# Softmax sums applied once per tile, fillers in the first units, weight rounding on GpSimd, and a new order in units 12 to 15

## The edit

The reciprocals of the row sums are no longer multiplied into each unit's scores. The exponentials' sums are kept per tile (sums0). Once per tile VectorE takes 32 reciprocals per row, GpSimd spreads them over 16 columns a head, TensorE turns them, ScalarE copies them back over the same buffer, and VectorE multiplies the tile's accumulated output by them before it is rounded. The high halves of the quantised weights are rounded by GpSimd instead of ScalarE, and the last low half moves from VectorE to GpSimd. The filler matmuls (warm_up) go from 2 to 3, 4 and 2 at three places in the first units. Scores of units 8 to 15 are computed 128 columns wide, a unit in one bank, three banks in turn. Some steps of units 12 to 15 and just behind them (values of unit 13, statistics, layer norm, the low halves of V0) stand at other places.

```diff
 SBUFS = 4
-NORM_DVE = (FIRST1 - 2,)
 PARTS = 4
...
 WARM = 10
-WARM_RAMP = 2
+WARM_AT = {1: 4, 2: 2}
 X_PARTS = 2
...
 WF_AT = {8: 0, 9: 1, 10: 2, 11: 3}
-WF_HI_AT = {10: 0, 11: 1, 12: 2, 13: 3}
 SPLIT1 = 2
...
         QB, QTB, OB, OUTB = 2, 3, 6, 7
+        RB = 3
+        turned_recs = spread[:].rearrange("p h g d -> p (h g d)")
...
         def score_bank(n, half):
+            if NKV <= n < FIRST1:
+                return banks[(n - NKV) % 3]
             return banks[(2 * (n % 2) if n < FIRST1 else 0) + half]
+        def score_cols(n, h):
+            w = width(n)
+            at = h * P if NKV <= n < FIRST1 else (h % 2) * S
+            return slice(at, at + w)
...
         x_lo, wf_hi, wf_lo = sem("x_lo"), sem("wf_hi"), sem("wf_lo")
-        wf_lo_dve = sem("wf_lo_dve")
         w0_loaded = [sem(f"w0_loaded{i}") for i in range(len(W0_LOADS))]
...
                 last = nc.vector.tensor_tensor_reduce(
-                    out=scores_sb[:, i, h, 0:w], in0=score_bank(n, half)[:, (h % 2) * S:(h % 2) * S + w], in1=table,
+                    out=scores_sb[:, i, h, 0:w], in0=score_bank(n, half)[:, score_cols(n, h)], in1=table,
                     scale=scale, scalar=CEILING, op0=ALU.add, op1=ALU.min, accum_out=rowmin[:, i, h:h + 1])
...
                 row = scores_sb[:, i, h, 0:width(n)]
+                total = sums0[:, n // NKV, h, n % NKV:n % NKV + 1] if n < FIRST1 else rowsum[:, i, h:h + 1]
                 last = nc.scalar.activation(row, row, ACT.Exp, bias=rowmin[:, i, h:h + 1], scale=-1.0,
-                                            accum_out=rowsum[:, i, h:h + 1])
+                                            accum_out=total)
             last.then_inc(exp_done, 1)
...
         def unit_norm(pool, n, heads=range(GRP)):
-            hold(pool, rec_ready, n + 1)
+            hold(pool, rec_ready, n - FIRST1 + 1)
             view, scale = norm_views(n, heads)
...
-            v.wait_ge(rec_ready, n + 1 if n < UNITS - 1 else n + 2)
+            v.wait_ge(rec_ready, NKV + 1)
             view, scale = norm_views(n, heads)
...
             p = parts_before(n) + part
-            if n in NORM_DVE:
-                pe.wait_ge(norm_done_dve, NORM_DVE.index(n) + 1)
+            if n < FIRST1:
+                pe.wait_ge(exp_done, 2 * n + 2)
             else:
-                pe.wait_ge(norm_done, n + 1 - sum(m < n for m in NORM_DVE))
+                pe.wait_ge(norm_done, n - FIRST1 + 1)
                 if n == UNITS - 1:
-                    pe.wait_ge(norm_done_dve, len(NORM_DVE) + 1)
+                    pe.wait_ge(norm_done_dve, 1)
             if p == parts_before(FIRST1) - 1:
-                pe.wait_ge(scores_read, 2 * (FIRST1 - 2) + 1)
+                pe.wait_ge(scores_read, 2 * (FIRST1 - 2) + 2)
             elif p >= len(TURN):
...
+        def row_recs(v, j):
+            v.wait_ge(exp_done, 2 * NKV * (j + 1))
+            if j:
+                v.wait_ge(spread_ready, j)
+            nc.vector.reciprocal(recs0[:], sums0[:, j]).then_inc(recs_ready, 1)
+        def spread_recs(pool, j):
+            if j:
+                pool.wait_ge(scaled, j)
+            hold(pool, recs_ready, j + 1)
+            nc.gpsimd.tensor_copy(spread[:], recs0[:].unsqueeze(3).broadcast_to([P, GRP, NKV, HD0])
+                                  ).then_inc(spread_ready, 1)
+        def turn_recs(pe, j):
+            pe.wait_ge(spread_ready, j + 1)
+            if j == 0:
+                pe.wait_ge(scores_read, 2 * NKV)
+            else:
+                pe.wait_ge(recs_taken, j)
+            for h in range(GRP):
+                last = nc.tensor.transpose(banks[RB][:, h * P:(h + 1) * P],
+                                           spread[:, h].rearrange("p g d -> p (g d)"), ident)
+            last.then_inc(recs_full, 1)
+        def take_recs(act, j):
+            act.wait_ge(recs_full, j + 1)
+            nc.scalar.activation(turned_recs, banks[RB][:], ACT.Copy).then_inc(recs_taken, 1)
+        def scale_out(v, j):
+            v.wait_ge(recs_taken, j + 1)
+            v.wait_ge(pv_done, (j + 1) * NKV)
+            nc.vector.tensor_tensor(turn_bank(j)[:], turn_bank(j)[:], turned_recs, ALU.mult).then_inc(scaled, 1)
         def out_hi(act, k):
-            act.wait_ge(pv_done, (k + 1) * NKV if k < TILES else FIRST1 + k - TILES + 1)
+            if k < TILES:
+                act.wait_ge(scaled, k + 1)
+            else:
+                act.wait_ge(pv_done, FIRST1 + k - TILES + 1)
             if k >= 2:
...
-        def wf_split_hi(act, i):
-            act.wait_ge(dequantized, i + 1)
-            nc.scalar.activation(Wh[1][:, i, :], qv[:, i, :].bitcast(F32), ACT.Copy).then_inc(wf_hi, 1)
+        def wf_split_hi(pool, i):
+            hold(pool, dequantized, i + 1)
+            nc.gpsimd.tensor_copy(Wh[1][:, i, :], qv[:, i, :].bitcast(F32)).then_inc(wf_hi, 1)
...
-        WO0_HI_AT = {1: 2, 3: 3}
-        WO0_LO_AT = {2: 1, 4: 2, 6: 3}
-        T_OUT, T_OUT_LO, T_WO, T_SUM, T_STATS, T_APPLY, T_X1 = 9, 10, 10, 12, 12, 13, 14
+        T_RECS = (6, FIRST1 - 2)
+        T_OUT, T_OUT_LO, T_WO, T_SUM, T_APPLY, T_X1 = 9, 10, 10, 12, 14, 14
...
             wo0_split_hi(pool, 1)
-            unit_norm(pool, 0)
             wo0_split_lo(pool, 0)
-            for n in range(FIRST1):
-                if n == T_APPLY:
-                    hold(pool, consts_set, 3)
-                    norm_rstd(pool, LN["attn0", 0])
-                if n + 1 < FIRST1 and n + 1 not in NORM_DVE:
-                    unit_norm(pool, n + 1)
-                if n in WO0_HI_AT:
-                    wo0_split_hi(pool, WO0_HI_AT[n])
-                if n in WO0_LO_AT:
-                    wo0_split_lo(pool, WO0_LO_AT[n])
-                if n in WF_HI_AT and WF_HI_AT[n] < KC - 1:
-                    wf_split_lo(pool, WF_HI_AT[n])
-                if n == 7:
-                    add_bias(pool, 0, 0)
+            wo0_split_lo(pool, 1)
+            for k in (2, 3):
+                wo0_split_hi(pool, k)
+                wo0_split_lo(pool, k)
+            add_bias(pool, 0, 0)
+            spread_recs(pool, 0)
+            for k in range(KC):
+                wf_split_hi(pool, k)
+                wf_split_lo(pool, k)
+            hold(pool, consts_set, 3)
+            norm_rstd(pool, LN["attn0", 0])
+            spread_recs(pool, 1)
             add_bias(pool, 0, 1)
...
             add_bias(pool, 1, 0)
+            norm_rstd(pool, LN["ffn0", 0])
             chunk_lo("V0")
-            norm_rstd(pool, LN["ffn0", 0])
             chunk_lo("V1")
...
             unit_exp(act, 1, 0)
+            part_hi(act, 0)
             unit_exp(act, 1, 1)
-            for n in range(FIRST1):
+            part_hi(act, 1)
+            unit_exp(act, 2, 0)
+            unit_exp(act, 2, 1)
+            for n in range(1, FIRST1):
                 parts = list(range(parts_before(n), parts_before(n + 1)))
...
                 part_hi(act, parts[-1])
+                if n == NKV:
+                    take_recs(act, 0)
                 if n == T_OUT:
                     out_hi(act, 0)
-                if n in WF_HI_AT:
-                    wf_split_hi(act, WF_HI_AT[n])
...
-            chunk_hi("V0")
+            take_recs(act, 1)
+            chunk_hi("V0", range(2))
             out_hi(act, 1)
+            chunk_hi("V0", range(2, KC))
             chunk_hi("V1", range(3))
...
             unit_min(v, 1, 0)
-            unit_rec(v, 0)
             bank = a_wait_hi("vt")
...
             unit_min(v, 1, 1)
+            part_lo(v, 0)
             unit_min(v, 2, 0)
             for n in range(FIRST1):
+                if n == FIRST1 - 3:
+                    part_lo(v, parts_before(n) - 1)
                 if n + 2 < FIRST1:
                     unit_min(v, n + 2, 1)
-                if n + 1 < FIRST1:
-                    unit_rec(v, n + 1)
-                if n == T_STATS + 1:
+                if n == FIRST1 - 3:
+                    norm_stats(v, LN["attn0", 0])
+                if n == 0:
+                    part_lo(v, 1)
+                if n == T_RECS[0]:
+                    row_recs(v, 0)
+                if n == T_RECS[1]:
+                    row_recs(v, 1)
+                if n == FIRST1 - 3:
                     norm_moments(v, LN["attn0", 0])
-                if n == FIRST1 - 3:
-                    part_lo(v, parts_before(n) - 1)
-                if n + 1 in NORM_DVE:
-                    unit_norm_dve(v, n + 1)
-                if n == FIRST1 - 2:
-                    v.wait_ge(wf_hi, KC)
-                    nc.vector.tensor_tensor(Wl[1][:, KC - 1, :], qv[:, KC - 1, :].bitcast(F32),
-                                            Wh[1][:, KC - 1, :].bitcast(F32), ALU.subtract).then_inc(wf_lo_dve, 1)
                 if n == FIRST1 - 1:
                     x_turn_lo(v, X1_TURN[0])
-                if n and n != FIRST1 - 3:
+                if n > 1 and n != FIRST1 - 3:
                     part_lo(v, parts_before(n) - 1)
+                if n == T_OUT:
```

(57 more changed lines are left out.)

## The computation

```python
x = L0_attn_x                                  # (4, 256, 512)
x = layernorm(x + attn0(x))                    # 32 heads of 16, 8 KV heads, causal softmax, biases, Wo
x = layernorm(x + x @ dequantized(q_scales, q_vals).T + bias)   # codes - 128, times a scale per block of 32
x = layernorm(x + attn1(x))                    # 32 heads of 128, 8 KV heads, w_qkv, w_o, sqrt-distance bias
x = layernorm(x + x @ tiled(kernel))           # int8 codes, 64 distinct rows repeated 8 times

# attn0
scores = einsum('bhqd,bhkd->bhqk', q, k) / sqrt(16)
p = softmax(where(causal, scores, -1e9), axis=-1)
out = einsum('bhqk,bhkd->bhqd', p, v)          # then @ Wo + bo
```

## The kernel as it stood

| | |
|---|---|
| time, median of 3 runs | 197.07 us (195.97 to 206.78) |
| the profiled execution's own time | 196.13 us |
| its span, slowest core | 194.3 us (cores 191.7 to 194.3) |
| granted TensorE clock, by core | 0.979 to 0.993 |
| PE busy | 174.6 us (90%) |
| DVE busy | 159.0 us (82%) |
| ACT busy | 138.3 us (71%) |
| POOL busy | 108.8 us (56%) |

### Its profile

The page is one execution under the profiler, slowest core; times in us unless marked ns, Lnnn a source line. Parts: engine busy times, 40 slices in busy tenths (PEclk is TensorE's granted clock), DMA queues, the critical chain, the costliest instruction groups (busy, mean ns, idle before and its releaser), DMA issues. The chain is left out here.

```text
span 194.3 us, 3330 instructions; the slowest of 8 cores (191.7 to 194.3 us)
## 1 busy us (share of the span) xinstructions
PE 174.6 (90%) x1011; PEld 146.9 (76%) x1011; DVE 159.0 (82%) x416; ACT 138.3 (71%) x370; POOL 108.8 (56%) x84
## 2 busy tenths in 40 slices
PE   7599769999998897999998998999999999989950
PEld 5399658888875784887897987887888788866830
DVE  6365799988899899677699659999898999887373
ACT  6366899999999745455854676997888888973200
POOL 8155598989377743642370307395949394934001
PEclk9979999999999999999999999999999999999995
DMA  5991789999930006375546600847576736000001
GB/s 74 270 349 47 163 226 244 229 317 322 352 150 0 3 0 216 93 226 180 192 189 216 221 0 0 244 192 241 191 263 194 260 150 216 3 2 2 0 0 54
DMA packets 6721, 30.57 MB, mean 157 GB/s; under 512 B 944, under 2 KB 1968, under 8 KB 3760
## 3 DMA queue, kind: packets, MB, share of 16 engines
q1 hardware_dynamic: 6272, 29.90, 47.7%
q10 hardware_dynamic: 432, 0.46, 1.4%
HBM read 27.74 MB, written 0.26 MB: 144 GB/s over the span
## 5 line engine op out<-in xcount | busy, mean ns | idle before, releaser
L383 POOL TENSOR_TENSOR scores_sb<-scores_sb,rowrec 128x1024 f32<-128x1024 f32 (+1 forms) x23 | 38.8, 1687 | 38.6 <-DVE rowrec L373 29.6
L366 ACT ACTIVATE scores_sb<-scores_sb,rowmin 128x256 f32<-128x256 f32 (+1 forms) x96 | 44.6, 472 | 7.8 <-DVE rowmin L356 7.6
L560 DVE TENSOR_TENSOR Wl<-raw,Wh 128x512 fp32r<-128x512 f32 x54 | 48.7, 932 | 0.0
L567 POOL TENSOR_TENSOR Wl<-raw,Wh 128x512 fp32r<-128x512 f32 x26 | 39.0, 1512 | 13.4 <-ACT Wh L553 13.4
L553 ACT ACTIVATE Wh<-raw 128x512 fp32r<-128x512 f32 x80 | 44.8, 626 | 1.9 <-PE bank L1237 1.8
L356 DVE CUSTOM_DVE_ANT_0 scores_sb<-bank,tables 128x256 f32<-128x256 f32 (+1 forms) x96 | 31.8, 374 | 3.1 <-PE bank L1201 1.5
L428 DVE TENSOR_TENSOR PTl<-bank,PTh 128x512 fp32r<-128x512 f32 x40 | 26.7, 683 | 1.1 <-ACT PTh L424 0.9
L416 PE MATMUL bank<-first,scores_sb 128*128 128x128 f32 x160 | 23.1, 275 | 2.6 <-POOL scores_sb L383 2.4
L424 ACT ACTIVATE PTh<-bank 128x512 fp32r<-128x512 f32 x40 | 23.1, 595 | 3.3 <-PE bank L416 3.1
L416 PEld LDWEIGHTS bank<-first,scores_sb 128*128 128x128 f32 x160 | 18.3, 141 | 7.2 <-POOL scores_sb L383 3.8
L366 ACT ACTIVATION_READ_ACCUMULATOR scores_sb<-scores_sb,rowmin 128x1 f32 x96 | 18.9, 197 | 0.0
(11 more groups left out here) (150 smaller groups left out, 422.3 us busy)
## 6 DMA issues: line engine op xcount, KB each, us to landing
raw<-chunks_in SPq DMA_DIRECT2D x20, 1024.0 KB, 5.5
W0raw<-w_in SPq DMA_DIRECT2D x5, 256.0 KB, 7.9
wo<-wo_in SPq DMA_DIRECT2D x1, 1024.0 KB, 9.8
qv<-q_vals_in SPq DMA_DIRECT2D x1, 1024.0 KB, 8.1
qs<-q_scales_in SPq DMA_DIRECT2D x1, 1024.0 KB, 10.3
stacked<-terms_hi SPq DMA_DIRECT2D x4, 192.0 KB, 3.4
scores_sb<-xt_in SPq DMA_DIRECT2D x2, 256.0 KB, 7.4
stacked<-terms_hi SPq DMA_DIRECT2D x4, 128.0 KB, 3.0
```

The source lines that it names most:

```text
L366: last = nc.scalar.activation(row, row, ACT.Exp, bias=rowmin[:, i, h:h + 1], scale=-1.0, accum_out=rowsum[:, i, h:h + 1])
L383: nc.gpsimd.tensor_tensor(view, view, scale, ALU.mult).then_inc(norm_done, 1)
L560: nc.vector.tensor_tensor(Wl[s][:, j, :], raw[(c - 2) % SLOTS][:, j, :], Wh[s][:, j, :].bitcast(F32), ALU.subtract).then_inc(w_lo_dve, 1)
L567: nc.gpsimd.tensor_tensor(Wl[s][:, j, :], raw[(c - 2) % SLOTS][:, j, :], Wh[s][:, j, :].bitcast(F32), ALU.subtract).then_inc(w_lo_pool, 1)
```

## Measured

The kernel now needs 1.0% more time.

The changed kernel is slower, by about one per cent. Its median is 197.89 us over 15 runs, the kernel before's 196.18 us over 15 runs; the ratio is 1.0103, with a 95% interval of 1.0071 to 1.0135. In some runs a whole die runs at a lower clock; the comparisons leave those runs out, and where an experiment had few others, only its trace is used.

What follows compares the result with a forecast made beforehand. The prediction took ScalarE to bound the first layer's softmax stretch, TensorE close behind. ScalarE relief -1.6, the vanished wait -0.4 and tile 1's scaling +0.4 summed to -1.6 us, giving 195.2 us, range 192.3 to 197.6 us.

Steps and rivals of the forecast that it cites:

- ScalarE bounds the softmax stretch, so four roundings of 0.52 us moved off it are worth 2.1 us: First layer's softmax stretch from 24 us: four weight roundings leave ScalarE, -2.1 us; one copy added, net -1.6 us.
- The last turn of scores no longer waits for GpSimd, worth 0.4 us: End of the softmax stretch: a 0.90 us wait for GpSimd goes; 0.4 us counted, as x's turn ends nearly as late.
- The fillers cost nothing and the early turns bring nothing: First units: fillers fit into waits, 0; ScalarE already nearly gapless there, so about 0 gained.
- The scaling of tile 1 costs 0.4 us ahead of the second projection: Between tile 1's last values matmul and projection: scaling of about 0.7 us with its signal, charged at 0.4 us.
- The later stages keep what was won: Stages after the softmax stretch: TensorE in order, said to keep most of the -1.6 us.
- My way to the other side: VectorE's queue blocks at the second scaling, delaying later work some 3 us; 128-column scores dearer: 199 us, no separate chance.
- 195.2 us: Whole kernel: predicted time, with -1.6 - 0.4 + 0.4 = -1.6 us as the sum of terms.

## Review

### Why the prediction was wrong

The main cause of the slowdown is a collision of VectorE with GpSimd beside and behind the projection of tile 1 (the second projection), brought by the new order of V0's halves. V0 is the first chunk of layer 1's weights; its low halves are subtractions of 128x512, three on VectorE and one on GpSimd. The changed kernel lets GpSimd compute the norm's power (the reciprocal deviation) first and its low piece of V0 after it. That piece (1.35 us) then runs beside the two V0 pieces that VectorE has ahead of the norm's apply. They take 2.37 us instead of 1.28, x's second turn (its transposition on TensorE) comes 0.94 us later after the projection than before, and TensorE idles 1.42 us instead of 0.58. With GpSimd's piece alone held back until the norm was applied, the two pieces took 1.28 us and the turn came 1.13 us sooner. With V0's order on ScalarE and GpSimd put back alone, the kernel stood at 1.0019 of the one before (0.9988 to 1.0051) instead of 1.0103 (1.0071 to 1.0135).

The Trainium skill, "SBUF — State Buffer", section "SBUF: two separate sides", says that VectorE and GpSimd share one pair of ports to the memory; when a VectorE operation with two inputs in SBUF meets a GpSimd operation that reads SBUF, whichever starts first holds the pair for its whole instruction, and the other fully blocks. The traces agree: the low pieces have two such inputs, and in six collisions (both kernels and four of the runs) VectorE's piece ended 0.54 or 0.55 us after GpSimd's, whatever of it had overlapped.

Point by point, in the order of the prediction:

- *ScalarE bounds the softmax stretch, so four roundings of 0.52 us moved off it are worth 2.1 us.* This step failed. Before, ScalarE was at 9.82 of 10 us from 50 to 60, but TensorE was at 9.78, and from unit 11's turn to unit 13's (55.67 to 60.28 us) its instructions stand without a gap. A busy share near ten on two engines does not say which bounds. With the roundings put back on ScalarE in the changed kernel, the turns of units 11 to 14 moved by 0.04 us or less. ScalarE's relief ended as idle time: from 55 to 61 us it waits four times for VectorE's minima, 0.22 to 0.44 us each. At the second projection the whole change stood 0.14 us later than the kernel before, where the prediction's sum had it 1.6 us sooner. Which engine sets the pace of the kernel before in this stretch was not isolated.
- *The last turn of scores no longer waits for GpSimd, worth 0.4 us.* The wait of 0.90 us did go. But the values of unit 13 were put ahead of x's turn and the norm's statistics behind unit 15's minima, and the linear layer started 0.56 us later (45.65 against 45.09). With one unit's values already done, the second projection was then only 0.14 us late. The old order of these units alone gave a second projection 0.26 us later still. So this part was worth about nothing, where I had counted 0.4 us.
- *The fillers cost nothing and the early turns bring nothing.* Right: ScalarE's first exponential of unit 8 came 22.19 us after the turn of the value rows in the changed kernel and 22.27 in the one before (medians of eight cores). The projection of tile 0 is 0.39 us late all the same, and 0.40 without the scaling; what costs that in units 8 to 10 was not isolated.
- *The scaling of tile 1 costs 0.4 us ahead of the second projection.* Right in size: without the whole scaling that projection came 0.31 us sooner. But it cost nothing at the end, as it hid behind the V0 pieces: the ratio without it was 1.0109.
- *The later stages keep what was won.* This step failed too, and it is the one that made the kernel slower: measured were 0.94 us lost between the second projection and x's second turn. I took the work behind the second projection for TensorE's alone and followed only TensorE's queue. The change moved pieces in all three other queues there, and I priced none of it. My way to the other side did name VectorE's in-order queue and the norm, but put it down to the wait for the scaling, with 3 us; without the scaling the wait of 1.42 us stood as it was.
- *195.2 us.* The terms add up to -1.6 us, but the base that they start from is not stated: it would be 196.8 us, while the two times on record then were 196.13 and 197.07.

In sum, the schedule is 1.1 us longer, and stays so to the scores of layer 1 (85.12 against 84.00 us after the value rows, medians with the two slower cores in) and to the last instruction (175.32 against 174.24). The measured difference, 1.0 per cent, is about 2 us. The rest fits the clock. In the profiled execution two of eight cores fell to the 1.2 GHz level after TensorE had idled 1.42 and 0.78 us close together; the other six idled as long and kept the full clock. From 78 to 80 us the slowest core was granted 0.50:

```profile
76.00:78.00 2.00, 1.32 (x5) 1.11 (x6) 2.00 (x5) 2.00 (x5) 0.80 (x1) 0.89 0.80 311
78.00:80.00 2.00, 2.00 (x7) 1.52 (x6) 1.97 (x6) 0.62 (x2) 1.03 (x2) 0.50 0.43 180
```

On the two cores the next turn of x came 1.35 us later after the value rows than on the others (62.06 against 60.7), their last instruction 1.3 us later (176.56 and 176.60 against 175.3), and the time is that of the slowest core. The timed runs point the same way: a mean granted clock under 0.985 stands on 59 of 104 cores of the changed kernel, on 22 of 64 and 23 of 88 of the kernel before in two sets of runs, and on 8 of 88 with V0's order put back. The Trainium skill, "TensorE: Matmul & The Clock Gate", section "What's actually happening", describes the same two levels as a gate that idle time closes and activity opens; the rows agree as far as they go, since in the kernel before and with V0's order put back, where TensorE idled 0.58 and 0.33 us instead of 1.42, no core fell at this place. One core of the kernel before fell elsewhere, in its linear layer (0.50 from 64 to 66 us on core 6), and its second projection came 1.4 us later than on the others (51.53 against 50.15). That the lower clock makes up all of the remaining 0.9 us was not tested by itself.

### What to carry to other kernels

When two engines are both near full, moving work off one is worth nothing until it is known which of them the chain passes through; look for starts without gaps in the timeline, not at the shares. When work is reordered on GpSimd, look at what VectorE does in the same microsecond: an operation that is off the path can stop one that is on it. And a wait on TensorE near another that is already there may cost more than its length, on whichever core the clock falls.

### What the runs showed of the hardware

- A low piece of VectorE (two inputs in SBUF) that meets one of GpSimd is not slowed in proportion; it ends 0.54 or 0.55 us after GpSimd's, as if it had stood still until then. It took 1.76 us instead of 0.68 in the changed kernel. With the norm applied ahead of the pieces even the apply, with one tensor input, took 1.69 us for its two halves instead of 0.73. The statistics, also with one input in SBUF, were not held: 0.68 us (77.73 to 78.41) inside a GpSimd piece from 77.20 to 78.50, and 0.68 us with no GpSimd operation beside them. It goes both ways: with its piece held back, GpSimd took 3.24 us for two pieces of 1.3 each.
- Scores 128 columns wide are hardly cheaper than 256. Four of them take 0.48 us from start to start (56.68 to 57.16), four of the wide ones 0.56 in the kernel before (59.02 to 59.58). So half the columns won 0.08 us of 0.56, and something other than the columns sets the pace; what it is was not measured.
- Behind x's second turn the granted clock fell from 1.00 to 0.50 on two of eight cores with waits of 1.42 and 0.78 us on TensorE ahead of it, on five of eight with the same waits without the scaling, on four with GpSimd's piece held back (0.33 and 1.33 us), and on none with 0.33 and 0.78 us or 0.58 and 0.78 us. Which core falls is not the same from kernel to kernel.
